# GpSimd's low parts made and signalled chunk by chunk in a two-layer graph network

## The diff under test

Each low part that GpSimd makes is written by two instructions of one chunk (128x512) in place of one of two chunks (128x1024). Each of the two signals on its own, so the counter `lo_pool_ready` goes up by two per unit. TensorE waits ahead of the third product of both chunks: for the first chunk at one signal of the unit, for the second at both. VectorE's low parts stay one instruction with one signal; TensorE's second wait there asks for the same value again. The transfers' wait in `tile_done` uses the default, both signals.

```diff
-        def wait_lo(eng, unit):
+        def wait_lo(eng, unit, chunks=PAIR):
+
             if unit in LO_POOL:
-                eng.wait_ge(lo_pool_ready, LO_POOL.index(unit) + 1)
+                eng.wait_ge(lo_pool_ready, PAIR * LO_POOL.index(unit) + chunks)
             else:
                 eng.wait_ge(lo_vector_ready, LO_VECTOR.index(unit) + 1)
...
                         mm = split_products(dst, h_hi[:, c, :], h_lo[:, c, :], tile_hi[:, s, i, :], tile_lo[:, s, i, :],
-                                            start, stop, (lambda: wait_lo(pe, unit)) if i == 0 else None)
+                                            start, stop, lambda: wait_lo(pe, unit, i + 1))
...
                 s = tile_slot(unit)
-                pool.tensor_tensor(tile_lo[:, s, :, :], adj_unit(b, k), tile_hi[:, s, :, :].bitcast(F32),
-                                   ALU.subtract).then_inc(lo_pool_ready, 1)
+                for i in range(PAIR):
+                    pool.tensor_tensor(tile_lo[:, s, i, :], adj_unit(b, k)[:, i, :],
+                                       tile_hi[:, s, i, :].bitcast(F32), ALU.subtract).then_inc(lo_pool_ready, 1)
```

## What the kernel has to compute

```python
h = relu(layernorm(x))
inv_deg = 1.0 / (sum(adj, axis=1) + beta)
x = x + inv_deg[:, None] * (adj @ h + beta[:, None] * h) @ kernel + bias
h = relu(layernorm(x))
messages = h @ W_msg + b_msg
gates = sigmoid((messages @ W_q) @ (messages @ W_k).T / sqrt(128) + gate_bias) * adj * adj
updated = relu(concatenate([h, gates @ messages], axis=1) @ W_upd + b_upd)
x = x + layernorm(updated) * ln_gamma + ln_beta
```

## Where the time went without the edit

| what | value |
| --- | --- |
| time, median of 3 | 323.75 us (321.9 to 323.89) |
| profiled execution, its own time | 323.59 us |
| span of its slowest core in the records | 321.8 us |
| TensorE (PE) busy | 293.2 us, 91% |
| GpSimd (POOL) busy | 256.3 us, 80% |
| VectorE (DVE) busy | 257.1 us, 80% |
| ScalarE (ACT) busy | 200.3 us, 62% |
| chain of waits, low parts on GpSimd (L1008) | 12% of the span |
| chain of waits, low parts on VectorE (L830) | 3% of the span |
| chain of waits, degree sums on VectorE (L819) | 10% of the span |
| VectorE's degree sum of 128x1024, mean of 112 | 1226 ns |

### One profiled run, no edit

How to read it: one execution, slowest core, us unless ns; L and a number is a source line. 1 busy time by engine, 2 the same in 40 slices (tenths; PEclk the granted TensorE clock), 3 DMA queues, 4 the chain that set the end, 5 groups by cost and what they waited for, 6 DMA issues and landing times.

```text
span 321.8 us, 3764 instructions; the slowest of 8 cores (314.6 to 321.8 us)
## 1 busy us (share of the span) xinstructions
PE 293.2 (91%) x1197; PEld 207.6 (65%) x1197; DVE 257.1 (80%) x375; ACT 200.3 (62%) x294; POOL 256.3 (80%) x170
## 2 busy tenths in 40 slices
PE   7697854999997799999998999999998999999991
PEld 7342332887686566886686758875786668866651
DVE  1497836999999988798968987998799886994734
ACT  4364708185849784796539764886579746874631
POOL 2475677999899999997999979997999989970302
PEclk9999997599999999999999799999999999999997
DMA  6999999947599863999299935998599929950000
GB/s 167 281 374 253 261 330 337 285 164 275 231 235 386 323 232 125 295 354 380 56 252 363 384 145 169 335 357 319 148 299 336 348 84 314 325 235 0 3 2 33
DMA packets 13125, 78.79 MB, mean 245 GB/s; under 512 B 1584, under 2 KB 1840, under 8 KB 4656
## 3 DMA queue, kind: packets, MB, share of 16 engines
q1 hardware_dynamic: 11232, 72.23, 66.7%
q10 hardware_dynamic: 1872, 6.31, 7.0%
HBM read 78.27 MB, written 0.26 MB: 244 GB/s over the span
## 4 chain that ended last, share of the span: by engine, by line
PE 42%; DVE 17%; POOL 16%; DMA 15%; issue 4%; ACT 4%; SPq 1%; POOLq 0%; DVEq 0%; ACTq 0%
POOL tile_lo L1008 12%; DMA adj<-in_adj_t 10%; DVE deg_ps L819 10%; PE gate_agg_ps L487 8%; PE agg_ps L383 6%; PE agg_ps L379 6%; PE agg_ps L380 6%; PE agg_ps L396 5%; DMA x<-in_x 5%; DVE tile_lo L830 3%; ACT tile_hi L619 2%; PE scr L442 1%; PE logit_ps L379 1%; PE logit_ps L383 1%; PE logit_ps L380 1%
## 5 line engine op out<-in xcount | busy, mean ns | idle before, releaser
L1008 POOL TENSOR_TENSOR tile_lo<-adj,tile_hi 128x1024 fp32r<-128x1024 f32 x76 | 198.0, 2635 | 16.3 <-ACT tile_hi L619 16.1
L819 DVE TENSOR_TENSOR deg_ps<-deg_ps,adj 128x1024 f32<-128x1024 f32 x112 | 137.3, 1226 | 8.4 <-DMA adj<-in_adj_t 3.6
L619 ACT ACTIVATE tile_hi<-adj 128x1024 fp32r<-128x1024 f32 x98 | 101.4, 1053 | 47.0 <-PE agg_ps L383 27.9
L383 PE MATMUL agg_ps<-tile_lo,h_hi 128*128 128x512 f32 x196 | 79.3, 405 | 7.6 <-POOL tile_lo L1008 7.6
L379 PE MATMUL agg_ps<-tile_hi,h_hi 128*128 128x512 f32 x196 | 83.0, 423 | 3.2 <-ACT tile_hi L619 3.2
L380 PE MATMUL agg_ps<-tile_hi,h_lo 128*128 128x512 f32 x196 | 78.1, 398 | 0.0
L396 PE MATMUL agg_ps<-adj,msg 128*128 128x512 f32 x120 | 55.0, 597 | 7.3 <-DMA adj<-in_adj_t 7.2
L383 PEld LDWEIGHTS agg_ps<-tile_lo,h_hi 128*128 128x128 f32 x196 | 37.8, 193 | 19.8 <-POOL tile_lo L1008 12.0
L830 DVE TENSOR_TENSOR tile_lo<-adj,tile_hi 128x1024 fp32r<-128x1024 f32 x22 | 46.6, 2118 | 2.1 <-ACT tile_hi L619 2.0
L379 PEld LDWEIGHTS agg_ps<-tile_hi,h_hi 128*128 128x128 f32 x196 | 38.0, 194 | 11.9 <-issue 5.2
L380 PEld LDWEIGHTS agg_ps<-tile_hi,h_lo 128*128 128x128 f32 x196 | 37.9, 193 | 9.2 <-issue 1.9
(11 more groups left out here) (114 smaller groups left out, 360.1 us busy)
## 6 DMA issues: line engine op xcount, KB each, us to landing
adj<-in_adj_t SPq DMA_DIRECT2D x66, 1024.0 KB, 10.6
gate_adj<-in_adj_t ACTq DMA_DIRECT2D x12, 512.0 KB, 10.9
x<-in_x SPq DMA_DIRECT2D x8, 256.0 KB, 13.7
w_sb<-in_weights SPq DMA_DIRECT2D x1, 384.0 KB, 20.4
rows_sb<-in_rows SPq DMA_DIRECT2D x1, 256.5 KB, 18.5
out<-node_a SPq DMA_DIRECT2D x2, 128.0 KB, 1.7
cols_sb<-in_cols ACTq DMA_DIRECT2D x1, 16.5 KB, 3.4
```

What stands on the lines that cost most here:

```text
L383: return pe.matmul(dst, w_hi, m_lo, start=False, stop=stop)
L619: act.activation(tile_hi[:, tile_slot(unit), :, :], adj_unit(b, k), ACT.Copy).then_inc(hi_ready, 1)
L819: dve.tensor_tensor(deg_ps[:, :, :], deg_ps[:, :, :], here, ALU.add).then_inc(deg_added, 1)
L1008: pool.tensor_tensor(tile_lo[:, s, :, :], adj_unit(b, k), tile_hi[:, s, :, :].bitcast(F32), ALU.subtract).then_inc(lo_pool_ready, 1)
```

## Forecast, written ahead of the run

GpSimd and VectorE were taken to carry the kernel in turn; +1.2, -1.4 and -2.0 us sum to -2.2 us, some of it given back: from 323.75 to 322.3 us, 8 times in 10 between 319.0 and 326.0 us.

## Timing with the edit

Slower: a run takes 0.57% more time than it did.

| | kernel before | changed kernel |
| --- | --- | --- |
| median of 20 runs each | 322.59 us | 324.37 us |
| ratio, 95% interval | | 1.0057 [1.0034, 1.0080] |
| profiled run, slowest core's span | 321.8 us | 322.3 us |
| mean of the eight cores' spans in it | 318.0 us | 319.8 us |
| GpSimd busy | 256.3 us | 268.5 us |

The change made the kernel slower by 0.6%, about 1.8 us. The forecast was a small gain, 322.3 us from 323.75 us. The measured time lies within the forecast's range of 319.0 to 326.0 us, but the kernel moved the other way.

What follows compares the result with a forecast made beforehand.

Steps and rivals of the forecast that it cites:

- the extra instruction: On GpSimd, two half-size low parts cost 0.08 us more per unit; times 15 units on the chain, +1.2 us.
- the handover: From GpSimd to TensorE, one product left after the last signal in place of four, 0.7 us; two passes, -1.4 us.
- VectorE's gain: On VectorE's low parts, halved GpSimd instructions halve the wait: 0.45 us on some 5 of the 22, -2.0 us.
- TensorE's extra wait: On TensorE, the extra wait was taken as free.
- The strongest way to the other side: On GpSimd, each instruction pays the low part's 0.28 us excess; chain grows 15 times 0.36 us, to about 329 us.

## Looking back

### Why the prediction was wrong

The kernel became 0.6% slower, 322.59 to 324.37 us, because each low part in two GpSimd instructions costs more than the earlier handover to TensorE gives back: 4 to 5 us against about 3 us. The prediction had three terms, +1.2 us for the extra instruction, -2.0 us for VectorE and -1.4 us for the handover. The first two together were to give 0.8 us; measured together they cost 4.7 us, and there it failed.

**The mechanism that decided it was seen, but sized too small.** The prediction gave GpSimd's extra instruction 0.08 us a unit on some 15 units, 1.2 us. Measured without the earlier handover, but with whatever VectorE gains, it is the main cause of the loss: with the low parts in two halves and TensorE's single wait as before, the kernel took 329.41 us, 1.0147 [1.0107, 1.0187] of the kernel before (324.60 us on that chip); with one signal instead of two it took 328.79 us, 1.0132. That is 4 to 5 us. Two errors lie in the term. The price per unit was taken from two other operations of half size (starts 1.22 us apart); the low part's own halves start 1.25 us apart, so a unit costs 0.14 us more. And the number of units was read from the chain of the kernel before. GpSimd stood idle 16.3 us ahead of low parts before and 4.3 us after. Its low parts went from 12% of the chain of waits to 15%, and to 24% in the kernel with halves and one wait, on the slowest cores; in the mean of all eight cores from 16% to 34% and 33%. So the slower engine drew more of the chain to itself. An estimate from these shares: 33% of 324 us at 2.87 us each are some 37 units, and times 0.14 us that is 5.2 us, near the loss. It is no proof, for the same count (28% of 319 us at 2.64 us, times 0.12 us) says 4.1 us for one memset behind each whole low part, which cost 1.3 us.

**VectorE's gain was real, but it didn't shorten the kernel.** The prediction let the shorter GpSimd instruction halve VectorE's wait and counted 2.0 us on the path. (Its own 0.45 us on 5 units would be 2.25 us.) The wait did shrink, the mean low part from 2118 to 1735 ns on the slowest cores (0.38 us, with 0.45 forecast) and from 1.98 to 1.68 us over all. But VectorE fell from 17% to 1% of the chain there, to 4% in the mean of the cores, because GpSimd took its place in just the stretch where VectorE had set the pace: from about 46 to 84 us it held 44 to 50% of the chain before and nothing after. The kernel with halves and one wait has this relief too and is slower by 1.5%. This is the step that failed outright: a saving was summed over a chain that the same change moved to another engine. Without it the forecast would have been -0.2 us, practically no change. No run has VectorE's relief by halves alone, so that it was worth just nothing isn't shown. Another kernel suggests that VectorE's time is worth much where GpSimd's pace stays: with one of VectorE's two SBUF operands read from PSUM, which took its low parts to 1.22 us, and with memsets that held GpSimd's units at 2.59 us, the kernel took 0.9805 [0.9774, 0.9835] of the kernel before.

**The handover was sized too small, not too large.** It was put at two passes from GpSimd to TensorE of 0.7 us, 1.4 us. The wait by chunk gives back 1.0147 less 1.0057, 0.9 points or about 2.9 us. TensorE stopped for GpSimd 12 and 13 times rather than twice, and with the wait by chunk these stops shrink from 13.5 to 7.9 us on the slowest cores, from 11.9 to 7.4 us in the mean of the eight. **TensorE's extra wait** was taken as free, and alone it measured 0.9995 [0.9968, 1.0023]. **The strongest way to the other side** (the excess of 0.28 us paid once per instruction) did not come true: a unit grew from 2.64 to 2.87 us in recorded durations, by 0.23 us and not 0.36, and the mean distance of starts only from 2.62 to 2.75 us.

So the sum reads: halves about +4.7 us, VectorE's relief already in it, handover about -2.9 us, together the measured +1.8 us. The handover is the difference of the two measured kernels, so that the sum closes confirms nothing.

**What stays open** is why halves cost 1.3 to 1.5% where a memset behind each whole low part, which adds 0.12 us a unit against their 0.14, cost 0.4%, and two memsets (0.23 us) 0.9%. Putting the signal behind the memset changed nothing (1.0045). Taking away the clashes with VectorE left the halves' cost at 1.2 points. The traces tell where it arises. From GpSimd's first low part to its thirtieth, about 48 to 140 us, the kernel before took 89.6 us in the mean of the eight cores, one memset 90.8 to 91.0 us, two 91.9 us, the changed kernel 92.8 us, and halves with one wait 94.1 us; from there to the end they took 179.4 to 181.7 us, and not in that order. So the halves' excess, too, arises in these 92 us.

One reading is that memsets leave VectorE's low parts long, so that VectorE still sets part of the pace and hides them, while halves shorten those and leave all to GpSimd. From about 46 to 84 us VectorE holds 45 to 71% of the chain on every core of the two kernels with memsets behind whole low parts, and nothing in the changed kernel and those with halves and one wait, where GpSimd holds 32 to 79%. But this doesn't reach: two memsets slow GpSimd more than halves do (2.80 against 2.77 us a unit in the mean) and cost less, so GpSimd's pace with VectorE out of the way isn't all of it. The cause of this excess isn't shown. The mean granted TensorE clock was lower too, 0.970 over the cores and runs with halves and one wait against 0.975 before on the same chip, while with memsets it wasn't (0.978 against 0.976); whether that adds to the loss or only follows from TensorE's longer stops wasn't separated.

### What to carry to other kernels

Cutting a producer's instruction in two pays for a shorter handover with a fixed price on the producer. Where the producer is loaded as here, at 80%, measure that price on the very instruction, and count it on more than today's chain, because the slower engine will draw the chain to itself. A saving on one engine may only be summed if the chain is still there after the other terms have acted.

### What the runs showed that was not expected

VectorE can be passed over many times. In the kernel before, behind whole low parts, each of its waits ended with the GpSimd instruction that was running; the longest of its instructions took 3.4 us, its own 1.2 us in it. With four instructions per unit one degree sum reading two SBUF tiles took 18.55 us while 24 low-part instructions went ahead of it, the eight of its kind took 9.9 us in the mean, and the kernel took 1.1472 of its time. With two per unit a long one was seen once in the eight cores of the profiled run (a sum of 7.9 us), and once with one wait (7.1 us). The Trainium skill, SBUF — State Buffer, section "SBUF: two separate sides", says that of a GpSimd instruction and a VectorE one with two SBUF inputs the one that starts first gets the shared ports for the whole instruction and the other blocks fully; the single waits here agree, and the 18.55 us shows that the end of one GpSimd instruction need not be VectorE's turn.

GpSimd's price per instruction was steady: a unit in an undisturbed stretch took 2.36, 2.50 and 2.75 us in one, two and four instructions. The Trainium skill, GPSIMD Engine Reference, section "Instruction dispatch", says that each instruction goes through a resident software dispatcher at a cost of tens of cycles; these runs show the sum of all such parts, 0.13 to 0.14 us.
